# The last query tile's route at the head of the shared tiles, tables from step 10, and the query scale in ScalarE's copy

### What does this kernel compute?

```python
q = (layernorm(x) @ Wq + bq) / sqrt(16)      # 16 heads of 16
q, k = fq_sym(q, -1), fq_sym(k, -1)          # s = max|.| / 127, rounded
v = fq_sym(v, 2)
attn = fq_unsigned(softmax(q @ k.T))
x = x + tanh(g_xattn) * (attn @ v @ Wp + bp)
flat = layernorm(x)
scores = sqrt(softplus(flat @ router_w.T))
idx = top_k(scores + expert_bias, 4)
p = scores[idx] / scores[idx].sum()
swiglu = lambda x: silu(clip(x @ wg.T)) * clip(x @ wu.T) @ wd.T
x = x + tanh(g_ffn) * (sum of p_e * swiglu_e(flat) + swiglu_shared(flat))
```

### What does the change do?

Tile 15 gets slot numbers of its own, the group of tiles 13 and 14 gets earlier ones, the loop's slots end at step 10 and the tables start there, with two later points of the tables put two slots further on. ScalarE's copy of the projected queries multiplies by 0.25, and VectorE's multiplication of the reciprocal by 0.25 is dropped.

```diff
-        ROUTE_STEPS, ROUTE_SLOTS, NAMED_AT, Y_AT = 16, 6, 20, 32
+        ROUTE_STEPS, ROUTE_SLOTS, NAMED_AT, Y_AT = 10, 6, 22, 34
...
-        SCATTERS = [[(66 if g >= FIRST_OWN else 121) + (2 if g >= FIRST_OWN else 4 if g == FIRST_OWN - 1 else 6) * n for n in range(len(tiles) * K)] for g, tiles in enumerate(GROUPS)]
+        SCATTERS = [[(17 if g == len(GROUPS) - 1 else 41 if g == FIRST_OWN else 121) + (2 if g >= FIRST_OWN else 4 if g == FIRST_OWN - 1 else 6) * n for n in range(len(tiles) * K)] for g, tiles in enumerate(GROUPS)]
...
         def tensor_after(t):
             s = Slots()
-            yield from s.upto(5)
+            yield from s.upto(1 if t == LAST else 5)
...
-            yield from s.upto(25)
+            yield from s.upto(13 if t == LAST else 25)
...
-            yield from s.upto(117 if tiles[-1] < LAST - 1 else 71)
+            yield from s.upto(117 if tiles[-1] < LAST - 1 else 50 if tiles[-1] < LAST else 26)
...
-            vstep(nc.vector.tensor_scalar(sq[:, t, :], q_max[:], 0.25 / 127.0, 1e-8, ALU.mult, ALU.max))
+            vstep(nc.vector.tensor_scalar(sq[:, t, :], q_max[:], 1.0 / 127.0, 1e-8, ALU.mult, ALU.max))
             yield from s.upto(23)
-            vstep(nc.vector.reciprocal(q_rec[:], sq[:, t, :]))
-            yield from s.upto(24)
-            nc.vector.tensor_scalar(q_rec[:], q_rec[:], 0.25, None, ALU.mult).then_inc(q_scale, 1)
+            nc.vector.reciprocal(q_rec[:], sq[:, t, :]).then_inc(q_scale, 1)
...
         def vector_after(t):
             s, xt = Slots(), x_sb[:, t, :]
-            yield from s.upto(10)
+            yield from s.upto(2 if t == LAST else 10)
...
-            yield from s.upto(20)
+            yield from s.upto(5 if t == LAST else 20)
...
-            yield from s.upto(30)
+            yield from s.upto(14 if t == LAST else 30)
...
-            yield from s.upto(44)
+
+            OWN = (15, 19, 25, 31) if g == len(GROUPS) - 1 else (38, 42, 46, 54)
+            yield from s.upto(OWN[0] if own else 44)
...
-                for n_root in range(3):
-                    yield from s.upto(61 + 2 * n_root)
+                yield from s.upto(OWN[2])
+                for _ in range(3):
...
-                yield from s.upto(68 if own else 91 + i)
+                yield from s.upto(OWN[2] if own else 91 + i)
...
-            yield from s.upto(76 if own else 118)
+            yield from s.upto(OWN[3] if own else 118)
...
-            nc.scalar.copy(q_sb[:].rearrange("p h d -> p (h d)"), half_b).then_inc(q_copied, 1)
+            nc.scalar.activation(q_sb[:].rearrange("p h d -> p (h d)"), half_b, ACT.Copy, scale=0.25).then_inc(q_copied, 1)
...
-                yield from s.upto(48)
+                yield from s.upto(15 if t == LAST else 38 if g >= FIRST_OWN else 48)
                 act.wait_ge(minus_abs, g + 1)
                 act.wait_ge(choose_out, g)
                 nc.scalar.activation(w2[:, 0:n, :], w1[:, 0:n, :], ACT.Exp).then_inc(exp_small, 1)
...
-            yield from s.upto(14)
+            yield from s.upto(3 if t == LAST else 14)
```

More of the change, by code:

```diff
@@ L589, in tensor_after @@
             ins.then_inc(heads_turned, 1)
-            yield from s.upto(8)
+            yield from s.upto(2 if t == LAST else 8)
             pe.wait_ge(hT_out, t + 1)
-            yield from s.upto(9)
+            yield from s.upto(2 if t == LAST else 9)
             pe.wait_ge(wp_scaled, 1)
@@ L596, in tensor_after @@
             nc.tensor.matmul(half_a, ones3[:], bias3[:, 2 * D:3 * D], start=False, stop=True).then_inc(attn_mm, 1)
-            yield from s.upto(12)
+            yield from s.upto(3 if t == LAST else 12)
             pe.wait_ge(x_added, t + 1)
-            yield from s.upto(25)
+            yield from s.upto(13 if t == LAST else 25)
             pe.wait_ge(x2_normed, t + 1)
@@ L604, in tensor_after @@
             ins.then_inc(x2_turned, 1)
-            yield from s.upto(28)
+            yield from s.upto(14 if t == LAST else 28)
             pe.wait_ge(x2T_out, t + 1)
-            yield from s.upto(29)
+            yield from s.upto(14 if t == LAST else 29)
             for c in range(C):
@@ L610, in tensor_after @@
             ins.then_inc(logit_mm, 1)
-            yield from s.upto(32)
+            yield from s.upto(15 if t == LAST else 32)
             pe.wait_ge(logit_out, t + 1)
@@ L938, in vector_after @@
                                            op0=ALU.mult, op1=ALU.add).then_inc(x_added, 1)
-            yield from s.upto(11)
+            yield from s.upto(2 if t == LAST else 11)
             dve.wait_ge(x_added, t + 1)
             vstep(nc.vector.bn_stats(stat[:], xt))
-            yield from s.upto(12)
+            yield from s.upto(3 if t == LAST else 12)
             nc.vector.bn_aggr(mean_var[:], stat[:]).then_inc(mean_out, 1)
-            yield from s.upto(20)
+            yield from s.upto(5 if t == LAST else 20)
             dve.wait_ge(mean_out, t + 1)
@@ L968, in vector_route @@
                 nc.vector.tensor_scalar(pos, x, 0.0, None, ALU.max).then_inc(relu_out, 1)
-                yield from s.upto(50)
+                yield from s.upto(OWN[1])
                 dve.wait_ge(exp_small, g + 1)
@@ L972, in vector_route @@
                 nc.vector.tensor_scalar(w_3, w_2, 2.0, None, ALU.add).then_inc(plus_two, 1)
-            yield from s.upto(50 if own else 56)
+            yield from s.upto(OWN[1] if own else 56)
             dve.wait_ge(plus_two, g + 1)
@@ L979, in vector_route @@
                 vstep(nc.vector.tensor_tensor(w_4, w_3, w_3, ALU.mult))
-                yield from s.upto(54)
                 vstep(nc.vector.tensor_scalar(w_1, w_4, 1 / 15, None, ALU.mult))
@@ L984, in vector_route @@
                 vstep(nc.vector.scalar_tensor_tensor(out=w_1, in0=w_1, scalar=1.0, in1=w_3, op0=ALU.add, op1=ALU.mult))
-                yield from s.upto(58)
                 dve.wait_ge(relu_out, g + 1)
                 nc.vector.scalar_tensor_tensor(out=w_1, in0=w_1, scalar=2.0, in1=pos, op0=ALU.mult, op1=ALU.add).then_inc(soft_out, 1)
-            yield from s.upto(58 if own else 74)
+            yield from s.upto(OWN[1] if own else 74)
             dve.wait_ge(soft_out, g + 1)
@@ L1013, in vector_route @@
             for i in range(n):
-                yield from s.upto(70 if own else 103 + i)
+                yield from s.upto(OWN[2] if own else 103 + i)
                 dve.wait_ge(top4_out, g + 1)
@@ L1030, in vector_route @@
             for i, t in enumerate(tiles):
-                yield from s.upto(78 if own else 132 + i)
+                yield from s.upto(OWN[3] if own else 132 + i)
                 dve.wait_ge(keys_out, g + 1)
@@ L1516, in gpsimd_after @@
             nc.gpsimd.tensor_scalar(v, mean_var[:, 1:2], 1e-5, None, ALU.add).then_inc(var2_out, 1)
-            yield from s.upto(15)
+            yield from s.upto(4 if t == LAST else 15)
             pool.wait_ge(var2_out, t + 1)
```

### What did one profiled run look like?

How to read it: one execution, slowest core, us unless ns; L and a number is a source line. 1 busy time by engine, 2 the same in 40 slices (tenths; PEclk the granted TensorE clock), 3 DMA queues, 4 the chain that set the end, 5 groups by cost and what they waited for, 6 DMA issues and landing times.

```text
span 1096.0 us, 26555 instructions
## 1 busy us (share of the span) xinstructions
PE 934.3 (85%) x8984; PEld 568.0 (52%) x9112; DVE 935.8 (85%) x2056; ACT 808.7 (74%) x1534; POOL 630.9 (58%) x974
## 2 busy tenths in 40 slices
PE   4936999999999889889998788988895878987997
PEld 2412454544444444444444344444443767977876
DVE  5968999999999889989999799998996659775556
ACT  1336999899898878879898788888895223566875
POOL 7633555455454775768455875778766317026375
PEclk9959999999999989999999999999997789998999
DMA  5534999999999969999999888999789423547686
GB/s 193 111 63 81 174 189 160 218 195 194 185 180 167 169 116 180 164 187 199 184 175 160 147 146 164 163 190 176 131 153 202 172 70 119 155 141 206 192 258 185
DMA packets 501042, 181.26 MB, mean 165 GB/s; under 512 B 458279, under 2 KB 491303, under 8 KB 500906
## 3 DMA queue, kind: packets, MB, share of 16 engines
q1 hardware_dynamic: 493128, 160.36, 75.5%
q0 software_dynamic: 6144, 16.79, 5.4%
q10 hardware_dynamic: 1634, 2.39, 0.6%
HBM read 39.10 MB, written 27.13 MB: 60 GB/s over the span
## 4 chain that ended last, share of the span: by engine, by line
DVE 39%; PE 33%; issue 10%; POOL 9%; DMA 5%; ACT 3%; SPq 1%; POOLq 0%; ACTq 0%; DVEq 0%
DVE hmax L901 28%; PE banks L546 12%; PE banks L716 7%; PE banks L724 3%; POOL pU L1499 2%; DMA pT<-words 2%; ACT words L1302 2%; PE banks L688 2%; POOL x_rows L1592 2%; PE banks L506 2%; PE banks L577 1%; PE banks L570 1%; DVE xn L947 1%; PE banks L746 1%; PE banks L471 1%
## 5 line engine op out<-in xcount | busy, mean ns | idle before, releaser
L1302 ACT ACTIVATE words<-banks,nbias,sq 128x1024 uint8<-128x1024 f32 x512 | 612.8, 1204 | 91.0 <-PE banks L546 65.1
L901 DVE TENSOR_REDUCE hmax<-banks 128x1 f32<-128x512 f32 x1024 | 642.6, 681 | 25.9 <-PE banks L546 13.5
L546 PE MATMUL banks<-arena,qT 128*128 128x512 bf16 x1920 | 517.8, 386 | 85.2 <-DVE hmax L901 57.4
L546 PEld LDWEIGHTS banks<-arena,qT 128*128 128x128 bf16 x2048 | 169.3, 98 | 320.6 <-DVE hmax L901 192.5
L1499 POOL CAST pU<-pT 128x1024 bf16<-128x1024 uint8 x256 | 263.7, 1040 | 44.9 <-DMA pT<-words 31.6
L1492 POOL TENSOR_TENSOR nb_t<-umax,sq 128x2 f32<-128x2 f32 x128 | 24.9, 195 | 216.8 <-DVE umax L906 216.0
L570 PEld LDWEIGHTS banks<-arena,pT 128*128 128x128 f16 x2048 | 105.4, 96 | 53.7 <-issue 10.2
L570 PE MATMUL banks<-arena,pT 128*128 128x16 bf16 x2048 | 115.4, 170 | 11.3 <-issue 3.3
L572 PE MATMUL banks<-v_corr,minus_offset 128*128 128x16 f16 x1024 | 101.2, 170 | 0.0
L1302 ACT ACTIVATION_READ_ACCUMULATOR words<-banks,nbias,sq 128x1 f32 x512 | 100.6, 196 | 0.0
L1182 DVE TENSOR_SCALAR words<-banks 128x256 f32<-128x256 f32 x111 | 47.0, 424 | 59.3 <-PE banks L716 55.5
(11 more groups left out here) (315 smaller groups left out, 1052.3 us busy)
## 6 DMA issues: line engine op xcount, KB each, us to landing
arena<-in_experts SPq DMA_DIRECT2D x33, 384.0 KB, 4.3
pT<-x_rows SPq DMA_DIRECT2D x95, 128.0 KB
y_rows<-pU SPq DMA_DIRECT2D x95, 128.0 KB
pT<-words SPq DMA_TRANSPOSE x256, 4.0
x_rows<-zero_rows SPq DMA_DIRECT2D x16, 256.0 KB, 4.1
xn<-in_ctxT ACTq DMA_DIRECT2D x4, 512.0 KB, 7.0
out_y<-x_sb SPq DMA_DIRECT2D x16, 128.0 KB, 1.8
x_sb<-in_x SPq DMA_DIRECT2D x1, 1920.0 KB, 14.7
```

What stands on the lines that cost most here:

```text
L546: return nc.tensor.matmul(out, qT[:, t % QR, h, :], kT[:, h // 2, k0:k0 + 512], start=True, stop=True)
L901: nc.vector.tensor_reduce(hmax[:, u % MR, m:m + 1], bank(j % 3), AX.X, ALU.max).then_inc(max_out, 1)
L1302: nc.scalar.activation(out, banks[:, b0:b0 + 2, :].rearrange("p m (n o) -> p (m n) o", o=1), ACT.Exp, bias=nbias[:, u % MR:u % MR + 1], sc ...
```

### How long did it take before?

| what | value |
|---|---|
| median of three runs | 1092.18 us |
| the profiled execution's own time | 1097.33 us |
| its span, granted TensorE clock | 1096.0 us, 0.957 |
| TensorE matmul busy | 934.3 us (85%) |
| VectorE busy | 935.8 us (85%) |
| ScalarE busy | 808.7 us (74%) |
| GpSimd busy | 630.9 us (58%) |

### What did the forecast say?

VectorE was taken to bound attention, and TensorE's waits the part from the shared tiles on. The terms 6.5 + 6 + 2.5 made 15 us, some perhaps lost to later waits for stores: 1078 us, between 1070 and 1088.

### What happened to the run time?

The kernel now needs 1.0% less time.

The changed kernel takes 1083.62 us, the median of five runs (1082.08 to 1084.97), against 1092.18 us. The ratio to the kernel before on record is 0.9898 with a 95% interval of 0.9869 to 0.9927: faster by about 11 us, between 8 and 14. The medians themselves lie 8.6 us apart, inside that interval. A later timing of both kernels on one chip gave 0.9864 (0.9836 to 0.9893), about 15 us, so the size of the gain is known only to a few microseconds.

The account below looks back on a forecast made before the run.

Parts of the forecast that it names:

- The last tile's chain: Loop from shared tiles to first expert tile: scattered-rows wait goes, one 5.2 us mask wait stays; net gain about 6.5 us.
- The shares four steps earlier: Tables in the loop: shares come four steps, 6.2 us, earlier, cutting TensorE's 6.81 us idle before gathered rows; 6 us back.
- The dropped multiplication: Attention, on VectorE: 16 multiplications of 0.164 us with their step wait are saved, about 2.5 us.
- The sum's unpriced part: The 15 us total: later waits for stores may take some of it, with no size given.
- later waits for stores: Waits for stores that may take some of the summed 15 us; no size or place given.
- The strongest way to the other side: First loop steps: TensorE waits in each at low clock, tables slow VectorE, stores stay the limit; about 1096 us; slower 0.05.

### Why was the prediction right in direction and left out what the tail lost?

The main cause of the gain is two waits of TensorE, in the loop over shared and expert tiles behind attention, that the change shortens or removes. The route of the last query tile (its choice of experts and the scatter of its rows), packed into fewer steps, takes 7.2 us out of the first sixteen steps (46.1 to 38.9). The tables (which rows belong to which tile, and the shares), begun at step 10 instead of 16, take 6.0 us out of steps 44 to 66 (48.6 to 42.6) and give back about 2 us before them. Each number is a mean over traces: three of kernels with the old slots, two of the changed one. The multiplication dropped from VectorE adds 3 us or a little more in attention, and about 5 us are lost in attention's tail, between its last maximum and the last tile's head output.

The predicted time of 1078 us lies 5.6 us under the measured one. How far the predicted gain of 15 us was too large is less sure, as the two timings gave about 11 and about 15 us; what the sum left out is read from the traces.

- **The last tile's chain, predicted 6.5 us: right.** The step said that TensorE's wait for the scattered rows of the experts would go and that one wait for the mask of chosen experts, 5.2 us, would stay at the front. The scatters' wait is gone and the mask's wait is 5.50 us. Steps 0 to 16 are 7.2 us shorter, and steps 16 to 44 are 0.6 us longer. With the tables put back at step 16, steps 16 to 44 took 51.47 us instead of 53.55, so the tables' earlier place cost 2.1 us; 2 us had been estimated for VectorE, though in steps 10 to 15. It came later, in steps 20 to 28: there GpSimd's wide table operations fall together with VectorE's last shared adds, VectorE's two-input operations took up to 1.25 and 1.37 us where they take 0.28 and 0.29 alone, and those steps took 22.0 us for eight.
- **The shares four steps earlier, predicted 6 us: right.** VectorE's wait for the first gathered rows went from 6.72 to 1.92 us. With the tables alone put back at step 16, that wait was 6.93 us again and the gain of these steps gone. The gather starts 1.83 us after the shares in the kernel before and after alike, so the shares set its start and not the landing of the rows' own stores, as had been assumed. With what the tables cost from step 16 to 44, their move is worth about 3 us from step 16 to 110.
- **The dropped multiplication, predicted 2.5 us: right in mechanism, somewhat low.** Alone it made the kernel 0.23 to 0.77% faster, 2.5 to 8.4 us. In VectorE's timeline it saves 0.2 us a tile, 3 us in all, and 4 to 4.6 us with the three tiles of each trace in which the multiplication itself was drawn out to 0.26 to 0.79 us. The sum had taken the usual 0.164 us for all sixteen. Attention was 3.4 us shorter in the trace with it alone dropped than the mean of the two of the unchanged kernel, but traces of one and the same attention differ by up to 4.9 us, so this alone shows nothing.
- **The sum's unpriced part: here the prediction missed.** It added 15 us and let "later waits for stores" take some. The loss lay elsewhere, in a part of the diff that it gave no term at all: the earlier slots of tiles 13 and 14. They lie inside attention's last units, and there three scatters ran on GpSimd between the last tile's sum and its scale. The tail grew from 17.7 us (mean of three traces) to 22.6. With only these scatters put back behind attention the tail was 19.4 us, the scale followed the sum after 0.59 us instead of 4.00, and the kernel took 1075.38 us beside 1081.26 for the whole change on that chip. Of the 4.9 us lost in the tail, the scatters thus explain 3.2. The rest goes with the sum itself, which came 18.3 us after the last maximum, and 18.5 us with the scatters back, but 15.4 us with the whole route of tiles 13 and 14 back and 15.3 to 16.3 us with the old slots. That this delay is the wait of 6.90 us in which TensorE stands at the mask of tiles 13 and 14 in front of the last heads fits these traces, but was not tried alone.
- **The strongest way to the other side didn't happen.** It said that TensorE would wait in every one of the first steps at the low level of its clock and that the tables would hold up VectorE, for about 1096 us. TensorE does stand at the low level of its clock through most of the tail (granted 0.64 over it) and in the first shared tiles, but it did so before as well (0.77 over the tail of the unchanged kernel's second profile), and from step 16 to 44 it is at 1.00.

As a balance of the traces: 7.2 - 0.6 + 6.0 in the loop to step 66, 0.4 from there to the end, 3.5 in attention (mean of two traces each), less 4.9 in the tail and 0.4 between the head output and step 0: 11.2 us. That the first ratio gives 11.1 is partly chance, as attention's share is surer from VectorE's timeline than from these means.

### What carries over to other kernels?

A list of slots says in which order an engine does things, not when: before moving work to earlier slots, look up what else stands in that engine's order there and whether it is on the path. Fire-and-forget work, such as a scatter nobody waits for yet, goes behind the short operation that everything waits for. Give a term in the sum to every part of a diff, also to the one that looks like a detail of another; the part without a term cost 4.9 us in attention's tail here.

### What did the runs show that was not expected?

A scatter of 128 rows holds GpSimd for 0.97 us plus 0.30 us of idle time to the next, so three in a row hold up what stands behind them by about 3.5 us. The Trainium skill, DMA: Bandwidth & Descriptors, section Anatomy of one DMA, calls the generation of descriptors on this path small and says that many can be emitted before their cost shows. In this trace each of these indirect scatters holds GpSimd for 0.97 us, which is not small in front of an operation of 0.28 us; how much of it is the generation of descriptors the trace doesn't show.

VectorE's product of 128 by 128 took 4.14 us instead of 0.29 while GpSimd ran one wide product. The timeline of both in the kernel after:

```profile
951.12 4.09 POOL L1649 TENSOR_TENSOR pT<-qT 128x2048 f32<-128x2048 bf16 x1
...
951.23 4.14 DVE L1189 TENSOR_TENSOR words<-words 128x128 f32<-128x128 f32 x1
...
955.93 0.29 DVE L1189 TENSOR_TENSOR words<-words 128x128 f32<-128x128 f32 x1
```

The Trainium skill, SBUF — State Buffer, section Terms, says that the two engines take a shared pair of ports in turn, for a whole instruction, and that the loser fully blocks. The trace agrees: VectorE's 4.14 us end 0.16 us after GpSimd's 4.09.
